# Vision tower on one core: a gated mixture's contraction split 128 + 64, earlier expert loads, and a reordered start and norm in large attention

## The chip, the cores and the metric

One core of a Trainium2 chip runs the whole program. The metric is the device time of one execution in microseconds (us); the time before is the median of three runs.

## What is computed

The input is 32 images of 3 x 96 x 96. Patches of 16 x 16 become 36 tokens per image of width 192, 1152 tokens in all. Four pairs of an attention part and a feed-forward part follow, each adding its output to the residual and normalising its input first. All of it is float32. The parts that matter here, from the reference:

```python
# large attention: 4 layers of T5 style, layers 1 and 3 with a mixture
nx = t5_layer_norm(h, ln1[i])
...
scores = jnp.einsum('bqhd,bkhd->bhqk', q, k) + bias
h = h + ctx @ attn_o[i]
nx = t5_layer_norm(h, ln2[i])
y = jax.nn.relu(nx @ ffn_wi[i]) @ ffn_wo[i]
if i in MOE_LAYERS:
    y = y + moe_ffn(nx.reshape(-1, d), gate_w[mi], moe_w1[mi], moe_w2[mi])
h = h + y
# two-layer mixture: 8 experts, 192 -> 768 -> 192, top 2
h = jax.nn.gelu(jnp.einsum('nc,ech->neh', x_flat, w1) + b1[None], approximate=False)
expert_out = jnp.einsum('neh,ehc->nec', h, w2) + b2[None]
# gated mixture: 16 experts and a shared one of twice the width, 192 -> 96 -> 192, top 4
h = jax.nn.silu(jnp.einsum('th,ehi->tei', x, gWg) + gbg) * (jnp.einsum('th,ehi->tei', x, gWu) + gbu)
out_e = jnp.einsum('tei,eih->teh', h, gWd) + gbd
moe_out = jnp.einsum('te,teh->th', c, out_e)
shared = (_silu(x @ sWg + sbg) * (x @ sWu + sbu)) @ sWd + sbd
```

(The last line joins two of the reference.)

## The kernel before

The program is a row of stages: patches and convolution, small attention (12 layers), large attention, sharp attention, a regroup from image tiles to row tiles, linear mixture, difference attention, two-layer mixture, a regroup, decay attention, a regroup, gated mixture, the end. Each stage opens its own semaphores (`stage_semaphores`, L49) and closes with a barrier of all engines, so a stage ends only when the last engine, SyncE's queue of DMA issues included, is through with its list. Within a stage each engine has its own instruction list, in the order in which the code of its block is written, and engines meet only at semaphores. SyncE issues the loads; a load's semaphore rises by 16 when it has landed. The residual stays in SBUF, in 11 tiles of 108 tokens (three images) in the image stages, and in 9 tiles of 128 tokens in the row stages. TensorE takes float32 in two passes, so the profile counts two matmuls for each that the code writes.

**Gated mixture** (`stage_gated_experts`, L3087). The shared expert is cut into two, so there are 18 experts of hidden width 96. A loop of 3 turns runs 18 steps each, one for every expert and every block of three tiles (384 tokens). In a step TensorE computes gate and up for step s and the down projection for step s − 1. The contraction over 192 channels is cut into 96 + 96: `S.xt`, the transposed input (`inner_T_gated`), has 96 partitions and two planes, and each expert's weights (`w_0`, `w_1`, one for even and one for odd experts) are 96 rows of gate, up, down and biases. Gate and up are each two matmuls (L3143) that sum in one PSUM bank, over 96 rows and 384 columns; the down projection is one per tile (L3153). ScalarE takes silu of the gate (L3166), VectorE multiplies it with up (`i_hidden`, L3222) and adds weighted outputs to the residual (L3232). Ahead of the loop `Mixture` (L2480) does what all mixtures share: small loads on SyncE (`sp_small`), transposes of the normalised input (L174) with ScalarE's copies, a router matmul (L191) over the nine tiles, and the bias term.

**Two-layer mixture** (`stage_two_layer_experts`, L2544). The weights of its eight experts live in the `Ahead` object (L2602), which is allocated ahead of the difference attention. `sp_clear` writes zeros to the DRAM rows into which tokens are scattered; `sp_load` requests for each expert w1 (97 rows: 192 channels as 96 rows of two, and a bias row, L2620) and w2 (128 rows, L2621). Before the change all of that is issued by SyncE in the difference attention (`stage_difference_attention`, L2308), behind that stage's own loads `d_qkv`, `d_wo` and `d_lambda`. VectorE's first instruction in the difference attention (L2425) reads `d_lambda`. The linear mixture (`stage_linear_experts`, L2624) comes before it and loads only its small tensors and `e_w` (L2640). In the two-layer mixture the small loads `f_router`, `f_router_bias`, `f_r_before` and `f_out_bias` come first, and the router waits for all four.

**Large attention** (`stage_large_attention`, L2057). Four layers in two pairs; the second layer of each pair has the mixture. Work runs through `Wide`, slots of four or three tiles with four PSUM banks handed round. At the start VectorE normalises three blocks of tiles twice, plainly and with the first layer's gains (L2215 on); ahead of the second normalise of block 0 it waits for `consts_in` to reach 32, which counts both `la_gains` and `la_r_before` (from `before8`). SyncE's order at the start is w_qk, gains, w_v, a store of the residual, before8, and others. Contractions over 192 channels are already cut into 128 + 64 here: L1639 is the values' 128-row part, L1643 the 64-row parts of two tiles, which sit on different halves of the array; the transposes (L1600 to L1602) put the upper 64 channels on both halves.

Within a slot `dve_wide_add` (L1990) adds the outputs that TensorE has in a bank (L1995) to the residual and frees the bank, and for each tile whose norm comes next it takes statistics (L1999), aggregates (L2001) and the mean square (L2003). GpSimd takes the inverse roots of them (`pool_wide_roots`), and `dve_wide_apply` (L2007) applies them (L2015). TensorE's output projections (L1705), next layer's queries and keys (L1612) and others wait for banks that L1995 frees. GpSimd also does the long subtraction of maxima (L1924) and multiplication by inverse sums (L1928) of the softmax. At the end of a pair the mixture's picked outputs are fetched in three groups, one for each block, added by `dve_picks` (L612, its two lines L620 and L622), and the three blocks are normalised for the next layer (the loop behind it in L2215 on), after which TensorE transposes them and starts the next pair.

## Time and profile before

| what | value |
|---|---|
| median of 3 runs | 4059.06 us (4059.05 to 4059.82) |
| profiled execution | 4065.63 us |
| its span | 4063.7 us |
| TensorE busy | 3285.9 us, 81% |
| VectorE busy | 1860.3 us, 46% |
| ScalarE busy | 1156.3 us, 28% |
| GpSimd busy | 843.4 us, 21% |
| mean granted TensorE clock | 0.894 |

In the rows below PE is TensorE, DVE VectorE, ACT ScalarE, POOL GpSimd, and SPq SyncE's queue of DMA issues. PE's busy time is a count of overlapping passes, so the distance between the starts of two groups tells more than the durations: a group that starts before the sum of start and duration of the one ahead had no wait. The profiled execution is 2 us longer than its span and 6.6 us longer than the median.

### The profile page before, as it was taken

The page shows a single profiled execution, that of the slowest core. Times are in us where ns is not written, and L with a number is a line of the kernel's source. Part 1 is how long each engine was busy: PE and PEld are TensorE (multiplying, and loading weights), DVE is VectorE, ACT ScalarE, POOL GpSimd, SP SyncE. Part 2 cuts the span into 40 slices and gives each one's busy share as a digit, 9 for nine tenths or more (in the row PEclk, how much of TensorE's full clock was granted, in tenths as well). Part 3 has the DMA queues.
Part 4 walks back from the last instruction along what each step waited for, and adds up shares of the span by engine and source line. Part 5 has one row for each costly group of instructions (what it writes and reads, how often), then busy time and mean ns, then how long its engine had stood idle before and what let it go on. Part 6 is the DMA issues. An engine that isn't in the chain of part 4 may idle for free. (4 is left out here: it accounts for less than half of the span.)

```text
span 4063.7 us, 64126 instructions
## 1 busy us (share of the span) xinstructions
PE 3285.9 (81%) x25519; PEld 2234.3 (55%) x25519; DVE 1860.3 (46%) x4444; ACT 1156.3 (28%) x2392; POOL 843.4 (21%) x1101
## 2 busy tenths in 40 slices
PE   6499999999999998599986979995968573186599
PEld 6266666666656656356664736564735452165365
DVE  1454555555555555344442335452343358323444
ACT  1134343433434343243331133331114100011111
POOL 0022222222222222123322123232103104121000
PEclk7699999999999999699997989997979685588699
DMA  3200000000000000210032020022010111111000
GB/s 124 67 12 27 29 29 20 15 24 29 29 20 21 18 29 20 72 54 18 18 88 65 19 68 18 18 59 64 19 48 1 30 44 49 41 49 53 24 18 26
DMA packets 76422, 149.90 MB, mean 37 GB/s; under 512 B 8941, under 2 KB 54255, under 8 KB 74767
## 3 DMA queue, kind: packets, MB, share of 16 engines
q1 hardware_dynamic: 69635, 133.14, 10.3%
q0 software_dynamic: 6512, 12.83, 1.0%
q8 instruction: 204, 3.34, 0.3%
q14 instruction: 71, 0.58, 0.0%
HBM read 125.07 MB, written 28.43 MB: 38 GB/s over the span
## 5 line engine op out<-in xcount | busy, mean ns | idle before, releaser
L1212 POOL TENSOR_TENSOR sa_var_eps<-sa_meanvar,sa_power 128x1 f32<-128x1 f32 x216 | 47.3, 219 | 1037.4 <-DVE sa_meanvar L1320 1036.3
L1289 DVE TENSOR_REDUCE sa_nmax<-ps 108x12 f32<-108x1296 f32 (+1 forms) x132 | 193.3, 1464 | 126.5 <-PE ps L903 126.5
L1315 DVE TENSOR_TENSOR sa_sum<-ps,sa_x 128x192 f32<-128x192 f32 x216 | 75.5, 350 | 348.6 <-PE ps L985 223.5
L985 PE MATMUL ps<-sa_w,sa_hidden_T 128*128 128x192 f32 x1296 | 227.7, 329 | 0.0
L985 PEld LDWEIGHTS ps<-sa_w,sa_hidden_T 128*128 128x128 f32 x1296 | 208.5, 190 | 3.8 <-issue 2.5
L1097 ACT ACTIVATE sa_x_T<-ps 128x256 f32<-128x256 f32 x216 | 76.6, 383 | 397.6 <-PE ps L854 392.8
L859 PE MATMUL ps<-sa_x_T,sa_qkv_a 128*128 128x384 f32 x432 | 171.9, 522 | 18.8 <-ACT sa_x_T L1097 17.7
L1924 POOL TENSOR_TENSOR la_m_experts<-la_m_experts,la_max 108x1296 f32<-108x1296 f32 x44 | 103.6, 2354 | 350.4 <-DVE la_max L1977 350.4
L859 PE MATMUL ps<-sa_x_T,sa_w_a 128*128 128x384 f32 x432 | 170.2, 510 | 6.8 <-ACT sa_hidden_T L1135 6.3
L1113 ACT ACTIVATE sa_probs_T<-ps 108x1296 f32<-108x1296 f32 (+1 forms) x132 | 160.6, 1217 | 37.1 <-PE ps L919 36.7
L1974 DVE SCALAR_TENSOR_TENSOR la_m_experts<-ps,residual_images 108x1296 f32<-108x1296 f32 x44 | 66.1, 1501 | 196.4 <-PE ps L1658 196.3
L3143 PE MATMUL ps<-inner_T_gated,i_w 96*96 96x384 f32 x432 | 150.7, 494 | 0.7 <-DVE residual_rows L2052 0.7
L519 PE MATMUL ps<-la_m_experts,hidden_T_large 96*128 x400 | 142.1, 499 | 0.7 <-DVE hidden_T_large L573 0.7
L1135 ACT ACTIVATE sa_hidden_T<-ps,sa_h_bias 128x384 f32<-128x384 f32 x216 | 113.7, 577 | 100.7 <-PE ps L862 100.3
L1214 POOL TENSOR_TENSOR sa_rstd<-sa_var_eps,sa_power 128x1 f32<-128x1 f32 x216 | 133.4, 618 | 16.9
L1985 DVE TENSOR_REDUCE la_sums<-la_m_experts 108x12 f32<-108x1296 f32 x44 | 66.1, 1503 | 153.9 <-ACT la_m_experts L1833 153.9
L562 ACT ACTIVATE la_m_experts<-ps 128x384 f32<-128x384 f32 x100 | 49.1, 491 | 303.9 <-PE ps L519 303.9
L1928 POOL TENSOR_TENSOR la_m_experts<-la_m_experts,la_sums 108x1296 f32<-108x1296 f32 x44 | 104.1, 2367 | 149.1 <-DVE la_sums L1987 149.1
L1612 PE MATMUL ps<-inner_T_large,la_w_qk 128*128 128x432 f32 (+1 forms) x288 | 119.6, 534 | 10.9 <-DVE inner_images L1995 7.4
L919 PE MATMUL ps<-sa_queries_T,sa_keys_T 32*108 32x108 f32 (+1 forms) x3168 | 108.7, 266 | 10.1 <-DVE sa_queries_T L1282 10.1
L929 PE MATMUL ps<-sa_probs_T,sa_values 108*32 108x108 f32 (+1 forms) x3168 | 100.7, 261 | 17.9 <-ACT sa_probs_T L1113 15.7
L919 PEld LDWEIGHTS ps<-sa_queries_T,sa_keys_T 32*108 32x108 f32 (+1 forms) x3168 | 86.0, 168 | 46.8 <-DVE sa_queries_T L1282 33.4
(497 smaller groups left out, 7242.2 us busy)
## 6 DMA issues: line engine op xcount, KB each, us to landing
la_m_experts<-in_b_m SPq DMA_DIRECT2D x32, 576.0 KB
sa_w<-in_a_w SPq DMA_DIRECT2D x12, 576.0 KB, 3.7
sa_qkv_a<-in_a_qkv_a SPq DMA_DIRECT2D x12, 480.0 KB, 3.4
t_taps<-in_t_taps SPq DMA_DIRECT2D x1, 5103.0 KB
la_m_block_rows_in<-in_no_rows SPq DMA_DIRECT2D x2, 2462.5 KB, 11.6
f_experts<-in_f_w SPq DMA_DIRECT2D x8, 582.0 KB
sa_w_a<-in_a_w_a SPq DMA_DIRECT2D x12, 384.0 KB
la_w_qk<-in_b_qk SPq DMA_DIRECT2D x4, 1152.0 KB, 5.1
```

Source lines behind the costliest of these rows:

```text
L519: ins = pe.matmul(S.ps[:, half, 0:FF // 2], P.xt[0:r, b % 2, kc, :], w[0:r, bass.ds(offsets[b] + c0, FF // 2)], start=kc == 0, stop=kc == 1)
L859: pe.matmul(S.ps[:, ring.bank(name), 0:SPAN], a[i], xt[:, 0, c0:c0 + SPAN], start=True, stop=False)
L919: ins = pe.matmul(S.ps[0:w, j, c * w:(c + 1) * w], kt[r, c, cols(u)], qt[r, c, cols(u)], start=True, stop=True)
L985: ins = pe.matmul(S.ps[:, ring.bank(name), 0:DIM], h1[:, c, i * ROWS:(i + 1) * ROWS], w2[:, c, :], start=c == 0, stop=c == FCH - 1)
L1113: act.activation(probs[0:w, :, 0:CHUNKS * w], S.ps[0:w, 0:LANES, 0:CHUNKS * w], ACT.Exp, scale=0.25).then_inc(p_out.sem, 1)
L1135: act.activation(h1[:, m, :], S.ps[:, ring.bank(place), 0:SPAN], ACT.Gelu, bias=h_bias[:, m:m + 1]).then_inc(ring.empty_of(place), 1)
L1214: pool.tensor_tensor(rstd[:, g:g + 1], shifted[:, g:g + 1], power[:, 1:2], ALU.pow).then_inc(rstd_out.sem, 1)
L1289: dve.tensor_reduce(out, S.ps[0:w, 0:LANES, 0:CHUNKS * w].rearrange("p j (c k) -> p j c k", c=CHUNKS), AX.X, ALU.max, negate=True).then_in ...
L1612: pe.matmul(S.ps[:, A.ring.bank(name), 0:n], a[:, i * ROWS:(i + 1) * ROWS], A.L.xt[:, 0, c0:c0 + n], start=True, stop=False)
L1924: pool.tensor_tensor(heads, heads, col, ALU.subtract).then_inc(A.lessened, 1)
L1928: pool.tensor_tensor(heads, heads, col, ALU.mult).then_inc(A.weighed, 1)
L3143: ins = pe.matmul(S.ps[0:HALF, 2 * (s % 2) + part, 0:cols], up_gate(k, kc, part), S.xt[:, kc, c0:c0 + cols], start=kc == 0, stop=kc == 1)
```

## The change

It does five things in three stages.

1. In the gated mixture the 192 channels are cut into 128 + 64. `S.xt`, the router and each expert's weights get 128 partitions. Gate and up are each one matmul over rows 0 to 127; then the 64 remaining channels of gate are contracted in rows 0 to 63 and those of up in rows 64 to 127. For that the transposes become three a tile (the upper channels once to rows 0 to 63 and once to rows 64 to 127), in a loop by tile, and the router is large attention's `pe_wide_router`.
2. The clear and experts 0 to 3 of the two-layer mixture are requested in the linear mixture, experts 4 to 7 in the difference attention. `Ahead` is allocated before the linear mixture.
3. In large attention the gains are loaded first and have a semaphore of their own; the store of the residual goes ahead of w_v; `before8` is waited for after all three blocks.
4. `dve_wide_add` does all sums of its units first, then all statistics, aggregates and mean squares.
5. `dve_picks` takes the groups to do, and each block's normalise follows its own picks.

```diff
@@ dve_picks
-def dve_picks(dve, own, S, P, turn, into):
-
-    for k, tiles in enumerate(P.groups):
+def dve_picks(dve, own, S, P, turn, into, groups=(0, 1, 2)):
+
+    for k in groups:
+        tiles = P.groups[k]
         dve.wait_ge(P.fetched[k].sem, P.fetched[k].at(turn, P.fetched[k].per))
@@ dve_wide_add
         dve.tensor_tensor(A.into[:, g, :], S.ps[0:TILE, A.ring.bank(name), 0:DIM], A.into[:, g, :],
                           ALU.add).then_inc(A.ring.empty_of(name), 1)
-        if (slot.t, kind, g) in A.normed and A.ff:
-            A.ring.emptied(dve, name)
-            dve.bn_stats(S.stats[:, g, :], A.into[:, g, :]).then_inc(own.sem, own.up())
-            dve.wait_ge(own.sem, own.n)
-            dve.bn_aggr(S.meanvar[:, g, :], S.stats[:, g, :]).then_inc(own.sem, own.up())
-            dve.wait_ge(own.sem, own.n)
-            dve.scalar_tensor_tensor(A.var_eps[:, g:g + 1], S.meanvar[:, g, 0:1], S.meanvar[:, g, 0:1], S.meanvar[:, g, 1:2],
-                                     ALU.mult, ALU.add).then_inc(A.var_out, 1)
+    if not A.ff or (slot.t, kind, slot.tiles[0]) not in A.normed:
+        return
+    for i in units:
+        g, name = slot.tiles[i], (slot.s, f"{kind}{i}")
+        A.ring.emptied(dve, name)
+        dve.bn_stats(S.stats[:, g, :], A.into[:, g, :]).then_inc(own.sem, own.up())
+    dve.wait_ge(own.sem, own.n)
+    for i in units:
+        g = slot.tiles[i]
+        dve.bn_aggr(S.meanvar[:, g, :], S.stats[:, g, :]).then_inc(own.sem, own.up())
+    dve.wait_ge(own.sem, own.n)
+    for i in units:
+        g = slot.tiles[i]
+        dve.scalar_tensor_tensor(A.var_eps[:, g:g + 1], S.meanvar[:, g, 0:1], S.meanvar[:, g, 0:1], S.meanvar[:, g, 1:2],
+                                 ALU.mult, ALU.add).then_inc(A.var_out, 1)
@@ stage_large_attention
+            sp.dma_start(gains[:, :, :], IN["b_gains"]).then_inc(gains_in, 16)
             load_qk(0)
-            sp.dma_start(gains[:, :, :], IN["b_gains"]).then_inc(consts_in, 16)
+            sp.dma_start(scratch, S.h[:, :, :]).then_inc(stored, 16)
             load_v(0)
-            sp.dma_start(scratch, S.h[:, :, :]).then_inc(stored, 16)
             sp.dma_start(R.before[:, :, :], IN["before8"][0:TILE]).then_inc(consts_in, 16)
...
                 if b == 0:
-                    dve.wait_ge(consts_in, 32)
+                    dve.wait_ge(gains_in, 16)
                 normalise(dve, own, S, BLOCKS[b], S.x, normed, 1e-6, gains[:, 0, :], root=True, done=A.x_ready.sem)
             dve_place_marks(dve, own, S, P)
+            dve.wait_ge(consts_in, 16)
             dve.wait_ge(bias_in, 16)
...
-                dve_picks(dve, own, S, P, m, S.x)
                 for b in range(3):
+                    dve_picks(dve, own, S, P, m, S.x, (b,))
                     normalise(dve, own, S, BLOCKS[b], S.x, normed, 1e-6, gains[:, 2 * t + 2, :], root=True,
@@ stage_difference_attention
-            ahead.sp_clear(sp, IN["no_rows"])
-            ahead.sp_load(sp, IN["f_w1"], IN["f_w2"], range(ahead.E))
+            ahead.sp_load(sp, IN["f_w1"], IN["f_w2"], range(ahead.E // 2, ahead.E))
@@ stage_linear_experts
             sp.dma_start(w[:, :, :, :], IN[prefix + "w"]).then_inc(loaded, 16)
+            ahead.sp_clear(sp, IN["no_rows"])
+            ahead.sp_load(sp, IN["f_w1"], IN["f_w2"], range(0, ahead.E // 2))
@@ stage_gated_experts
-        w = [sb(f"w_{k}", [HALF, 3 * DIM + 2]) for k in range(2)]
+        w = [sb(f"w_{k}", [ROWS, 3 * HALF + DIM + 2]) for k in range(2)]
...
-            X.pe_start(pe, S)
+            for g in range(S.tiles):
+                pe.wait_ge(X.x_ready.sem, X.x_ready.at(0, g + 1))
+                if g >= 2:
+                    pe.wait_ge(X.xt_out.sem, X.xt_out.at(0, g - 1))
+                pe.transpose(S.ps[:, 4 + g % 2, 0:ROWS], S.x[:, g, 0:ROWS], S.ident[:, :])
+                pe.transpose(S.ps[0:REST, 4 + g % 2, ROWS:2 * ROWS], S.x[:, g, ROWS:DIM], S.ident[:, :])
+                pe.matmul(S.ps[REST:ROWS, 4 + g % 2, ROWS:2 * ROWS], S.x[:, g, ROWS:DIM], S.ident[:, :], start=True,
+                          stop=True).then_inc(X.pe_xt.sem, 1)
+            pe.wait_ge(X.xt_out.sem, X.xt_out.at(0, S.tiles))
+            pe.wait_ge(X.small.sem, X.small.at(0, 64))
+            pe_wide_router(pe, S, R, E, X.router)
...
                         for part in range(2):
-                            for kc in range(2):
-                                ins = pe.matmul(S.ps[0:HALF, 2 * (s % 2) + part, 0:cols], up_gate(k, kc, part),
-                                                S.xt[:, kc, c0:c0 + cols], start=kc == 0, stop=kc == 1)
+                            pe.matmul(S.ps[0:HALF, 2 * (s % 2) + part, 0:cols], w[k % 2][:, part * HALF:(part + 1) * HALF],
+                                      S.xt[:, 0, c0:c0 + cols], start=True, stop=False)
+                        for part in range(2):
+                            half = slice(part * REST, (part + 1) * REST)
+                            ins = pe.matmul(S.ps[0:HALF, 2 * (s % 2) + part, 0:cols], w[k % 2][half, 2 * HALF:3 * HALF],
+                                            S.xt[half, 1, c0:c0 + cols], start=False, stop=True)
```

Three places show how rows move. First TensorE in the gated mixture's loop, before, a step's gate and up (`i_w`) and the down projection of the step ahead:

```order
L3143 MATMUL ps<-inner_T_gated,i_w 96x384 x4
L3149 REGISTER_ALU
L3152 ISA
L3153 MATMUL ps<-i_w,i_hidden 128x192
L3152 REGISTER_ALU
L3153 MATMUL ps<-i_w,i_hidden 128x192
L3152 REGISTER_ALU
L3153 MATMUL ps<-i_w,i_hidden 128x192
L3143 MATMUL ps<-inner_T_gated,i_w 96x384 x4
```

and with the change:

```order
L3160 MATMUL ps<-inner_T_gated,i_w 96x384 x2
L3164 MATMUL ps<-inner_T_gated,i_w 96x384 x2
L3170 REGISTER_ALU
L3173 ISA
L3174 MATMUL ps<-i_w,i_hidden 128x192
L3173 REGISTER_ALU
L3174 MATMUL ps<-i_w,i_hidden 128x192
L3173 REGISTER_ALU
L3174 MATMUL ps<-i_w,i_hidden 128x192
L3160 MATMUL ps<-inner_T_gated,i_w 96x384 x2
L3164 MATMUL ps<-inner_T_gated,i_w 96x384 x2
```

There are as many matmuls as before; of the four of gate and up the two at L3164 now have 64 rows each (ISA and REGISTER_ALU are the loop's and the waits' bookkeeping).

Second SyncE, from the linear mixture (`e_w`) into the difference attention (`d_qkv` on), before, where the branches are the border of the stages:

```order
L2640 DMA e_w<-in_e_w 96x3072
L2627 UNCONDITIONAL_BRANCH
L2345 UNCONDITIONAL_BRANCH
L2347 DMA d_qkv<-in_d_qkv 96x1152
L2348 DMA d_wo<-in_d_wo 96x384
L2349 DMA d_lambda<-in_d_lambda 128x32
L2615 DMA f_block_rows_in<-in_no_rows 64x9850
L2620 DMA f_experts<-in_f_w 97x1536
L2621 DMA f_experts<-in_f_w 128x1152
```

and with the change:

```order
L2649 DMA e_w<-in_e_w 96x3072
L2624 DMA f_block_rows_in<-in_no_rows 64x9850
L2629 DMA f_experts<-in_f_w 97x1536
L2630 DMA f_experts<-in_f_w 128x1152
...
L2636 UNCONDITIONAL_BRANCH
L2355 UNCONDITIONAL_BRANCH
L2357 DMA d_qkv<-in_d_qkv 96x1152
L2358 DMA d_wo<-in_d_wo 96x384
L2359 DMA d_lambda<-in_d_lambda 128x32
L2629 DMA f_experts<-in_f_w 97x1536
L2630 DMA f_experts<-in_f_w 128x1152
```

The clear and four pairs of loads (one of them shown) stand ahead of the border and of `d_qkv`, `d_wo` and `d_lambda`; four pairs stay behind them.

Third VectorE in large attention, two units of a slot whose tiles are normed next, before:

```order
L1995 TENSOR_TENSOR inner_images<-ps,inner_images 108x192
L1999 BN_STATS stats_large<-inner_images 108x6
L2001 BN_AGGR meanvar_large<-stats_large 108x2
L2003 SCALAR_TENSOR_TENSOR la_var_eps<-meanvar_large 108x1
L1995 TENSOR_TENSOR inner_images<-ps,inner_images 108x192
L1999 BN_STATS stats_large<-inner_images 108x6
L2001 BN_AGGR meanvar_large<-stats_large 108x2
L2003 SCALAR_TENSOR_TENSOR la_var_eps<-meanvar_large 108x1
```

and with the change:

```order
L1978 TENSOR_REDUCE la_max<-la_m_experts 108x12
L1996 TENSOR_TENSOR inner_images<-ps,inner_images 108x192 x2
L2003 BN_STATS stats_large<-inner_images 108x6 x2
L2007 BN_AGGR meanvar_large<-stats_large 108x2 x2
L2011 SCALAR_TENSOR_TENSOR la_var_eps<-meanvar_large 108x1 x2
L1986 TENSOR_REDUCE la_sums<-la_m_experts 108x12
```

The second sum, and so the bank that it frees, is no longer behind the first unit's statistics and mean square.

## Rows read from the trace of the kernel before

**Rows 1.** The page, part 1: busy us (share of the span) and instructions of each engine.
```profile
PE 3285.9 (81%) x25519; PEld 2234.3 (55%) x25519; DVE 1860.3 (46%) x4444; ACT 1156.3 (28%) x2392; POOL 843.4 (21%) x1101
```

**Rows 2.** Timeline, gated loop, PE and DVE: start us, us, engine, line, op, out<-in, count, [idle before <-releaser].
```profile
3872.38 2.74 PE L3143 MATMUL ps<-inner_T_gated,i_w 96*96 96x384 f32 x8
...
3874.96 1.14 PE L3153 MATMUL ps<-i_w,i_hidden 96*128 96x192 f32 x6
...
3875.94 2.74 PE L3143 MATMUL ps<-inner_T_gated,i_w 96*96 96x384 f32 x8
...
3875.78 0.61 DVE L3222 SCALAR_TENSOR_TENSOR i_hidden<-ps,i_w,i_silu 96x384 f32<-96x384 f32 x1 [1.97 <-ACT i_silu L3166]
```

**Rows 3.** Timeline, PE, large attention's values.
```profile
2435.51 1.54 PE L1639 MATMUL ps<-la_w_v,inner_T_large 128*108 128x384 f32 x4
2436.98 0.90 PE L1643 MATMUL ps<-la_w_v,inner_T_large 64*108 64x384 f32 x4
2437.81 1.54 PE L1639 MATMUL ps<-la_w_v,inner_T_large 128*108 128x384 f32 x4
```

**Rows 4.** Timeline, PE, router and transposes of gated mixture; router of large attention.
```profile
3818.67 1.86 PE L174 MATMUL ps<-identity,inner_rows 128*96 128x128 f32 x6 [2.65 <-DVE inner_rows L140]
3821.00 7.86 PE L191 MATMUL ps<-i_router,inner_T_gated 96*128 96x16 f32 x36 [0.47 <-ACT inner_T_gated L182]
...
2135.50 0.53 PE L2253 MATMUL ps<-la_gate,inner_T_large 128*108 128x8 f32 x2 [0.44 <-ACT inner_T_large L1803]
...
2136.42 0.53 PE L2253 MATMUL ps<-la_gate,inner_T_large 128*108 128x8 f32 x2
```

**Rows 5.** Timeline, SP's queue, DVE and PE, linear mixture to two-layer mixture.
```profile
3206.64 0.32 SPq L2640 DMA_DIRECT2D e_w<-in_e_w  x1
...
3310.43 0.42 DVE L283 SCALAR_TENSOR_TENSOR residual_rows<-ps,e_weights,residual_rows 128x192 f32<-128x192 f32 x1 [0.47 <-PE ps L2653]
...
3316.62 0.17 DVE L2425 TENSOR_TENSOR d_lambda<-d_lambda 128x16 f32<-128x16 f32 x1 [5.77 <-DMA d_lambda<-in_d_lambda]
...
3380.98 21.40 SPq L2621 DMA_DIRECT2D f_experts<-in_f_w  x1
...
3478.53 21.94 SPq L2621 DMA_DIRECT2D f_experts<-in_f_w  x1
...
3501.45 0.88 DVE L111 BATCH_NORM_STATS2 stats_rows<-residual_rows 128x6 f32<-128x192 f32 x3 [33.14 <-PEq L60]
...
3523.73 6.54 PE L191 MATMUL ps<-f_router,inner_T_rows 96*128 96x8 f32 x30 [7.34 <-DMA f_out_bias<-in_f_out_bias]
```

**Rows 6.** Windows: us, busy (x) of PE, PEld, DVE, ACT, POOL; PEclk, DMA share, GB/s.
```profile
3480.00:3500.00 20.00, 0.00 (x0) 0.00 (x0) 0.00 (x0) 0.00 (x0) 0.00 (x0) 0.50 0.06 26
3330.00:3420.00 90.00, 32.00 (x82) 21.74 (x82) 73.85 (x74) 9.72 (x28) 31.38 (x5) 0.59 0.13 47
1850.00:1950.00 100.00, 96.00 (x636) 61.93 (x636) 46.66 (x79) 37.03 (x78) 26.65 (x21) 1.00 0.02 7
```

**Rows 7.** Timeline, DVE, start of large attention; and the page, part 6 (count, KB, us to landing).
```profile
1707.86 1.25 DVE L140 TENSOR_SCALAR inner_images<-residual_images,meanvar_large,rstd_large 108x192 f32<-108x192 f32 x4
1717.32 1.14 DVE L111 BATCH_NORM_STATS2 stats_large<-inner_images 108x6 f32<-108x192 f32 x4 [8.22 <-DMA la_r_before<-in_before]
...
la_w_qk<-in_b_qk SPq DMA_DIRECT2D x4, 1152.0 KB, 5.1
```

**Rows 8.** Timeline, DVE, end of pair 0 in large attention.
```profile
2348.04 0.96 DVE L622 TENSOR_TENSOR inner_images<-inner_images,la_m_experts 108x768 f32<-108x768 f32 x1
...
2353.65 1.14 DVE L111 BATCH_NORM_STATS2 stats_large<-inner_images 108x6 f32<-108x192 f32 x4
```

**Rows 9.** Timeline, DVE, a norm; and line L1995: who waited for it (us, times).
```profile
1856.62 1.53 DVE L2003 SCALAR_TENSOR_TENSOR la_var_eps<-meanvar_large 108x1 f32<-108x1 f32 x1
...
  PE ps L1705: 8.5, 8
  PE ps L1612: 7.4, 12
```

More of the change, by code:

```diff
@@ L2480, with __init__ @@
 class Mixture:
[L2483 removed]
+    def __init__(self, nc, ctx, sem, S, prefix, E, outputs, bias_width=None, rows=HALF):
         def sb(name, shape):
@@ L2491, in __init__ @@
         self.R = router_buffers(nc, ctx, sem, S, prefix + "r_", E)
-        self.router = sb("router", [HALF, 2, E])
+        self.router = sb("router", [rows, 2, E])
         self.router_bias = sb("router_bias", [S.tile, bias_width or E])
@@ L2773, in allocate_sharp, with allocate_working @@
     return L
-def allocate_working(nc, ctx, S, suffix, attention=False):
+def allocate_working(nc, ctx, S, suffix, attention=False, rows=HALF):
     def sb(name, shape, dt=F32):
@@ L3282, in vit_tower @@
         with ExitStack() as late:
-            allocate_working(nc, late, W, "_gated")
+            allocate_working(nc, late, W, "_gated", rows=ROWS)
             stage_gated_experts(nc, W, IN)
```

35 lines of the change are left out of this document (20 added, 15 removed).

## The prediction

> **What bounds the kernel now.** I read the page's busy shares first: TensorE is busy for 81% of the span and VectorE for 46% [rows 1], so time is saved where TensorE's own work shrinks or where TensorE and VectorE both stand idle. Then I read the timeline, stage by stage, at each place that the diff touches. All sums are made against the profiled execution (4065.63 us); the median of the runs shown, 4059.06, lies 6.57 below it, and I carry the difference over unchanged. There are four parts, and they touch different stages, so they add.
>
> **1. Gated mixture, 128 + 64.** The loop has 54 steps (18 experts by 3 blocks). One step is 3.56 us: gate and up start at 3872.38, the down projection at 3874.96, the next step at 3875.94 [rows 2]. There is no wait between them, so TensorE sets the pace: 2.58 us are eight passes of 384 columns (0.32 each) and 0.98 the down projection. VectorE has the hidden block written at 3876.39 (3875.78 + 0.61), some 1.4 us after gate and up ended, and TensorE wants it only after the next gate and up, about 2.5 us after they ended; a step that is 0.3 shorter still leaves that hidden. The change keeps the number of passes at eight by the profile's count, four over 128 rows and four over 64 rows, and the 64-row ones of gate and up sit on different halves of the array. No row shows this step. The nearest is large attention's values, which have the same 384 columns and the same pair of halves: the full-height four take 1.47 us (2435.51 to 2436.98) and the half-height four 0.83 (2436.98 to 2437.81) [rows 3]. So the halves do run side by side: two pass-times of 0.32 and 0.19 for the change of height; the full ones are four and 0.19. That gives 2.30 for 2.58, so −0.28 a step, and over 54 steps, which all have 384 columns, **−15**. The other bound is 0: each change of height would then cost another 0.14 and eat what is saved.
> The Trainium skill, in TensorEngine Tiling (Array Packing), section Key Properties, says that changing the tiling mode, and not only the tile, drains the array; that speaks against a loop that changes height twice a step. By that rule the trace agrees: the 0.19 at each change in rows 3 is what such a drain would look like, and it is in the sum already.
> What it adds: the router. Before, 36 passes take 7.86 us for nine tiles, 0.87 a tile; large attention's 128 + 64 router needs 0.92 a tile at 108 columns (2135.50 to 2136.42) [rows 4]; scaled to 128 columns that is about 1.04, so +1.5. The transposes: two a tile become three. At 0.31 each (1.86 for six) that is +0.9 over the last block's three tiles, and two changes of height a tile (0.19 each) add 1.1; the first two blocks' are hidden behind VectorE's normalise (TensorE waited 2.65 for it) [rows 4]: +2. The weights' load grows from 222 to 247 KB per expert (96 × 578 and 128 × 482 values of 4 bytes) and has three steps, 10.7 us, to land in; hidden. **Part 1: −15 + 1.5 + 2 = −11** (rounded), bounds −15 and +4.
>
> **2. Experts requested earlier.** The SyncE queue is the place. In difference attention it issues the clear and eight experts. One expert's issue takes 24.39 us: 3380.98 to 3478.53 is four of them [rows 5]. In that stretch the DMA engines' mean share is 0.06, one of sixteen, at 26 GB/s [rows 6]: the 97-row w1 moves through one engine. The Trainium skill, in DMA: Bandwidth & Descriptors, section Why a DMA increments its semaphore by 16 and not by 1, says that a transfer uses the largest count up to 16 that divides its slowest dimension, so one engine for 97 rows; the trace agrees, with 0.06. The last issue ends at 3500.47 (3478.53 + 21.94), and the next stage can't start before: VectorE begins it at 3501.45 after 33.14 idle, so its last work ended at 3468.31 [rows 5]. The new stage's router then waits 7.34 more, until 3523.73, for the small load that stands behind the last w1 [rows 5].
> With the change the clear and four experts are issued behind e_w (3206.64). e_w and the clear (96 × 3072 and 64 × 9850 values, 1.2 and 2.5 MB) should be through at about 3222, at the 226 GB/s of a 1152 KB load in 5.1 us [rows 7]; four w1 later, 4 × 24.4, it is 3320. SyncE runs about 22 us ahead of the landing (the last issue ended at 3500.47, the last load landed about 3523), so its part of the linear mixture ends near 3298, and the stage itself at 3310.8 (3310.43 + 0.42) [rows 5]: it has 13 us to spare. What is late next is d_lambda. It landed at 3316.62 before; now it is behind the last w1's packets on that one engine, landing near 3324: **+7.3** on VectorE's chain (bounds 0, if the queue is through in time, and +12). The second four experts are issued until about 3400 and land by 3422, well ahead of 3475. So the two-layer mixture starts at 3468.31 + 7.3 + 1.7 = 3477.3 instead of 3501.45 (1.7 from a stage's last work to the next one's first is my estimate; from SyncE's last issue to VectorE's first work it is 1.0 here), −24.1; and the 7.34 at its router goes but for half a microsecond, −6.9. **Part 2: −31**, bounds −38 and −26.
>
> **3. Large attention.** (a) Gains first. VectorE waits 8.22 until 1717.32 for `before8`, fifth in the queue; it is ready at 1709.11 (1707.86 + 1.25) [rows 7]. The 729 KB of gains alone, at the front, land within the 5.1 us that 1152 KB take [rows 7], near 1709. w_qk, now second, lands some 8.3 us after the start (729 and 1152 KB at 226 GB/s), about 1712, before TensorE has its first block transposed. **−8**, bounds 0 and −8.2. `before8` is waited for later, after all three blocks, and is long there.
> (b) Picks by block. Before, the normalise of block 0 starts at 2353.65, after all picks; block 0's picks were ready at 2349.00 (2348.04 + 0.96) [rows 8]. −4.65 in pair 0, as TensorE only needs block 0 to begin; later blocks hide behind its projections. In pair 1 only a fetch's wait is saved, which I take as 0.5. **−5**, bounds −9 and 0.
> (c) Sums and statistics reordered. Today the variance (L2003, a single column) takes 1.53 at 1856.62 while GpSimd is subtracting maxima, and the second sum with TensorE's bank stands behind it [rows 9]. TensorE's waits for the sums are 8.5 in front of L1705 and 7.4 in front of L1612 [rows 9]. The reorder lets the second sum go ahead, but the third stands behind the apply (L2015), which takes 2.77 for two units because of GpSimd's next long operation, and the diff does not move that. I take a quarter of the 15.9 as regained, −4. Against it, at each pair's end the statistics of three units now come after the last sum, where two of them lay beside TensorE's work: two statistics at 0.29 (1.14 for four) [rows 7] and four small operations at 0.17 (as 3316.62) [rows 5], up to 1.3, taken as 1 a pair, +2. **−2**, bounds −16 and +3.
>
> **The sum:** −11 −31 −8 −5 −2 = **−57**. The profiled execution would be 4008.6, the median 4059.06 − 57 = **4002**.
>
> **Rivals.**
> *All of TensorE's waits come back in 3(c)* (−16 instead of −2): 3988. For it: the waits are put down to the sum. Against it: the apply holds the third sum. Chance 0.07.
> *The stall moves instead of going.* If the clear and e_w take longer, or the queue's room is smaller behind them, SyncE ends the linear mixture last, or d_lambda lands some 27 us late; then of part 2 only about −4 is left: 4029. For it: one engine carries 97.6 us of work inside a 104 us stage (3206.64 to 3310.8). Against it: the 22 us lead. Chance 0.08.
> *The halves don't run side by side here.* Their operands lie in one tile, read at different rows, as in rows 3, but with 96 output rows. Then gate and up take 8 × 0.32 + 2 × 0.19 = 2.94 instead of 2.58: +0.36 × 54 = +19 where I had −15, so 4036. Chance 0.07.
> *Slower: TensorE's clock.* Half-height passes leave half the array idle. The granted clock could fall to the lower of its two levels (1.2 instead of 2.4 GHz) in this loop, as it mostly did in the difference attention, at 0.59 with TensorE busy 32 of 90 us [rows 6]. A step would go from 3.28 to about 6.2; 54 of them are +158 against my forecast: 4160. It makes the kernel slower as soon as 20 of the 54 steps run so (57 / 2.9). Against it: the stretch 1850 to 1950, full of such pairs, was granted 1.00 with TensorE busy 96 of 100 us [rows 6], and the gated loop is as dense. Chance 0.03.
>
> **How the numbers follow.** The forecast has 0.75. Its own range adds the bounds as independent errors: some ±15 around 4002. With the first rival the low end is 3984; the high end is 4030, which takes in the queue's rival; the last two, 0.10, and about a tenth of the main case's chance stay outside. A measurement of this kernel can tell about 0.2%, 8 us, from no change: all cases but the last lie below 4051, so faster 0.96, same 0.01, slower 0.03.
>
> **What would show it.** Gated loop: steps of 3.28 with rows of four full and four half passes, 0.83 apart at the half. Two-layer mixture: VectorE's first statistics some 2 us after the difference attention's last work, where it was 33; d_lambda's wait near 13 instead of 5.77; a router with no wait for f_out_bias. Large attention: no wait for `before8`, the first statistics on inner_images right behind L140; block 0's normalise right behind its first picks; and L1996's sums in pairs, with TensorE's waits for them down by about 4 in all. I am wrong if the step is over 3.5, if SyncE is the last engine in the linear mixture, or if the difference attention's last work comes over 12 later than before, counted from the linear mixture's end.

## The result, and the profile after

The kernel with the change takes 4004.57 us (median of 4, 4004.38 to 4008.17), the kernel before 4059.44 beside it (4 runs). That is 54.9 less, a ratio of 0.986 with a 95% interval of 0.9844 to 0.9876. The forecast was 57 less, 4002. The profiled execution after took 4004.54, its span is 4002.7.

Cut at the first instruction of VectorE in each stage (or at the named place), the two traces give these lengths in us:

| stretch | before | after | difference | forecast |
|---|---|---|---|---|
| start to large attention | 1703.88 | 1702.70 | −1.2 | 0 |
| large attention, to TensorE's first transpose | 18.07 | 9.89 | −8.2 | −8 |
| two pairs, first transpose to router | 413.55, 412.31 | 413.20, 412.63 | 0.0 | −2 |
| two pairs, router to first pick | 211.55, 209.96 | 210.63, 211.05 | +0.2 | 0 |
| first pick to TensorE's transpose, pair 0 | 11.23 | 6.62 | −4.6 | −4.6 |
| first pick to the next stage, pair 1 | 26.40 | 25.93 | −0.5 | −0.5 |
| sharp attention and regroup | 197.92 | 196.97 | −0.9 | 0 |
| linear mixture to first use of `d_lambda` | 111.75 | 116.85 | +5.1 | +7.3 |
| from there to the two-layer mixture | 184.83 | 152.36 | −32.5 | −31.4 |
| two-layer mixture and regroup | 238.74 | 232.39 | −6.4 | −6.9 |
| decay attention and regroup | 65.38 | 65.24 | −0.1 | 0 |
| gated mixture, to the router | 15.43 | 17.36 | +1.9 | +2 |
| from there to the loop | 38.84 | 40.72 | +1.9 | +1.5 |
| loop and end | 203.86 | 188.16 | −15.7 | −15 |

The stretches for which the forecast had a change sum to −58.9, the span fell by 61.0, and the medians by 54.9: the profiled execution before was 6.2 above its median. Sharp attention with its regroup, which the change doesn't touch, took 193.1 to 197.9 in the fourteen traces of this study, so a single trace scatters by several us in stages that nobody changed.

The gated loop after, PE's timeline (start us, us, engine, line), and the window over most of the loop (PE, PEld, DVE, ACT, POOL busy, PEclk, DMA share, GB/s), beside [rows 2]:

```profile
3882.22 1.46 PE L3160 MATMUL ps<-inner_T_gated,i_w 128*96 128x384 f32 x4
3883.61 0.89 PE L3164 MATMUL ps<-inner_T_gated,i_w 64*96 64x384 f32 x4
3884.43 1.24 PE L3174 MATMUL ps<-i_w,i_hidden 96*128 96x192 f32 x6
3885.51 1.46 PE L3160 MATMUL ps<-inner_T_gated,i_w 128*96 128x384 f32 x4
```
```profile
3830.00:3990.00 160.00, 159.54 (x678) 87.38 (x676) 76.80 (x193) 30.22 (x50) 0.00 (x0) 1.00 0.10 25
```

A step is 3.29 (3882.22 to 3885.51) where it was 3.56: 1.39 full, 0.82 half, 1.08 down. The down projection is 0.10 longer than before; it now follows a group of another height. The granted clock is 1.00, its upper level (2.4 GHz).

The router after, one tile in 1.07 (3773.82 to 3774.89) where the forecast had 1.04 and 96 + 96 had 0.87:

```profile
3773.82 0.61 PE L2263 MATMUL ps<-i_router,inner_T_gated 128*128 128x16 f32 x2 [0.47 <-ACT inner_T_gated L3181]
3774.36 0.61 PE L2264 MATMUL ps<-i_router,inner_T_gated 64*128 64x16 f32 x2
3774.89 0.61 PE L2263 MATMUL ps<-i_router,inner_T_gated 128*128 128x16 f32 x2
```

The experts' way after, SyncE's queue, VectorE and TensorE, beside [rows 5]:

```profile
3260.84 21.87 SPq L2630 DMA_DIRECT2D f_experts<-in_f_w  x1
...
3295.18 0.42 DVE L283 SCALAR_TENSOR_TENSOR residual_rows<-ps,e_weights,residual_rows 128x192 f32<-128x192 f32 x1 [0.47 <-PE ps L2664]
3306.47 0.17 DVE L2434 TENSOR_TENSOR d_lambda<-d_lambda 128x16 f32<-128x16 f32 x1 [10.88 <-DMA d_lambda<-in_d_lambda]
...
3361.45 21.91 SPq L2630 DMA_DIRECT2D f_experts<-in_f_w  x1
...
3458.83 0.88 DVE L111 BATCH_NORM_STATS2 stats_rows<-residual_rows 128x6 f32<-128x192 f32 x3 [1.07 <-PEq L60]
...
3474.25 7.85 PE L191 MATMUL ps<-f_router,inner_T_rows 96*128 96x8 f32 x36 [0.47 <-ACT inner_T_rows L182]
```

SyncE's last issue in the linear mixture ends at 3282.7, 12.9 before the stage's last work at 3295.6. VectorE's wait for `d_lambda` has grown from 5.77 to 10.88. In the difference attention SyncE is through at 3383.4, and the two-layer mixture starts 1.07 after the last work instead of 33.14. Its router has no DMA ahead of it any more.

Large attention after, VectorE at the start and at the end of pair 0, beside [rows 7, 8]: statistics right behind L140 with no wait, and right behind the first block's picks.

```profile
1706.67 1.25 DVE L140 TENSOR_SCALAR inner_images<-residual_images,meanvar_large,rstd_large 108x192 f32<-108x192 f32 x4
1707.95 1.14 DVE L111 BATCH_NORM_STATS2 stats_large<-inner_images 108x6 f32<-108x192 f32 x4
...
2337.41 0.96 DVE L623 TENSOR_TENSOR inner_images<-inner_images,la_m_experts 108x768 f32<-108x768 f32 x1
2338.41 1.14 DVE L111 BATCH_NORM_STATS2 stats_large<-inner_images 108x6 f32<-108x192 f32 x4
```

And who waited for the sums (L1996 after, L1995 before) in us and times, beside [rows 9]:

```profile
  PE ps L1613: 13.9, 8
  PE ps L1640: 8.4, 4
...
  PE ps L1601: 1.3, 1
```

The waits in front of the output projections (L1705 before, 8.5) are gone, but those in front of the queries and keys (L1613, L1612 before) have grown from 7.4 to 13.9, and those in front of the values (L1640) are 8.4. Before, there were these besides the two of [rows 9]:

```profile
  PE ps L1639: 5.1, 6
  PE ps L1730: 2.7, 4
```

That is 23.7 in 30 waits before and 23.6 in 13 waits after: the same idle time in fewer and longer pieces. It isn't the same cost, as the lengths of the units show (*Sums alone*, below).

### The profile page after: what moved, and what is told of

Read it like the earlier page. It is cut to its first block and busy times, and to the rows that moved or that the text cites. A ratio compares the mean times of both kernels' runs of the same rounds, so it can differ in the third digit from the quotient of the medians.

```text
span 4002.7 us, 64158 instructions
## 1 busy us (share of the span) xinstructions
PE 3271.9 (82%) x25537; PEld 2206.2 (55%) x25537; DVE 1833.2 (46%) x4444; ACT 1154.6 (29%) x2392; POOL 841.7 (21%) x1101
## 5 line engine op out<-in xcount | busy, mean ns | idle before, releaser
L1136 ACT ACTIVATE sa_hidden_T<-ps,sa_h_bias 128x384 f32<-128x384 f32 x216 | 113.5, 576 | 100.9 <-PE ps L863 100.4
L1613 PE MATMUL ps<-inner_T_large,la_w_qk 128*128 128x432 f32 (+1 forms) x288 | 118.4, 534 | 17.2 <-DVE inner_images L1996 13.9
L930 PE MATMUL ps<-sa_probs_T,sa_values 108*32 108x108 f32 (+1 forms) x3168 | 100.2, 260 | 17.9 <-ACT sa_probs_T L1114 15.7
L860 PEld LDWEIGHTS ps<-sa_x_T,sa_qkv_a 128*128 128x128 f32 x432 | 75.6, 195 | 66.0 <-issue 31.7
L920 PEld LDWEIGHTS ps<-sa_queries_T,sa_keys_T 32*108 32x108 f32 (+1 forms) x3168 | 85.7, 167 | 46.8 <-DVE sa_queries_T L1283 33.7
```

Of the source, the lines that this page charges most:

```text
L860: pe.matmul(S.ps[:, ring.bank(name), 0:SPAN], a[i], xt[:, 0, c0:c0 + SPAN], start=True, stop=False)
L920: ins = pe.matmul(S.ps[0:w, j, c * w:(c + 1) * w], kt[r, c, cols(u)], qt[r, c, cols(u)], start=True, stop=True)
L930: ins = pe.matmul(S.ps[j * LANE:(j + 1) * LANE, ring.bank(name), c * w:(c + 1) * w], v[0:w, u, c * LANES + j, :], probs[0:w, j, c * w:(c + ...
L1136: act.activation(h1[:, m, :], S.ps[:, ring.bank(place), 0:SPAN], ACT.Gelu, bias=h_bias[:, m:m + 1]).then_inc(ring.empty_of(place), 1)
L1613: pe.matmul(S.ps[:, A.ring.bank(name), 0:n], a[:, i * ROWS:(i + 1) * ROWS], A.L.xt[:, 0, c0:c0 + n], start=True, stop=False)
```

## The experiments

Times are medians; "against before" is against the kernel before, run beside on the same chip. On those chips the kernel before had medians of 4061.25 to 4062.47 and single runs from 4057.5 to 4072, so a difference of a few us is read from the lengths of the stretches in the traces rather than from the totals.

**Parts alone.** Each is the kernel before with one part of the diff shown ahead.

*Gated mixture alone* (all of `stage_gated_experts`, `rows=` and the weights' layout):

> The kernel before with the gated mixture's 128 + 64 alone. Theory (the sum's first part, confirmed by the loop's rows of the whole change): 54 steps 0.28 shorter, -15, router and transposes +3.5, so about -11.5 against the kernel before: 4047.9. Rival (the gain comes in part from the earlier parts, for instance by a clock that is higher after them): less than -8. Steps should be 3.28 to 3.29.

Measured: 4049.97 (11 runs), 12.0 less than before, ratio 0.9974 (0.9965 to 0.9983). Its trace has the same three lengths in the gated mixture as the whole change within 0.6 (17.37, 40.72, 187.64). The theory holds.

*Experts alone* (the clear and experts 0 to 3 in the linear mixture):

> The kernel before with the earlier request of the two-layer mixture's experts alone. Theory: VectorE's 33.14 idle at the start of the two-layer mixture falls to about 1, the router's wait of 7.34 to 0.5, and d_lambda comes some 5 later (10.9 instead of 5.8): -34 in all, 4025.5. Rival (the traces' stage times are those of a disturbed profile before, and the true gain is that of my sum): -31 or less.

Measured: 4026.89, 35.1 less, ratio 0.9916 (0.9903 to 0.993). Linear mixture to `d_lambda` 116.10, then 152.64, two-layer mixture 232.09: together 34.5 less than in the kernel before. The theory holds, and the −31 of my sum was 3 to 4 short.

*Start alone* (gains first, own semaphore, store ahead of w_v):

> The kernel before with large attention's gains first, their own semaphore and the store ahead of w_v alone. Theory: the wait of 8.22 goes and nothing takes its place: -8.2, 4051.2. Rival (the later landing of w_qk or w_v takes some back further on in the first layer): -3 to -6.

Measured: 4055.05 (11 runs), 6.9 less, ratio 0.9983 (0.9974 to 0.9992). The stretch to the first transpose is 10.21 where it was 18.07, and the first layer behind it shows no new wait: from the first transpose to the router 411.98 (before 413.55). The total can't tell −8 from −6; the trace says −7.9.

*Only the semaphore*, the queue's order as before:

```diff
             load_qk(0)
-            sp.dma_start(gains[:, :, :], IN["b_gains"]).then_inc(consts_in, 16)
+            sp.dma_start(gains[:, :, :], IN["b_gains"]).then_inc(gains_in, 16)
...
-                    dve.wait_ge(consts_in, 32)
+                    dve.wait_ge(gains_in, 16)
```

> The kernel before, with only the semaphore: the gains stay second in the queue, behind w_qk, but VectorE waits for them alone, and for before8 after all three blocks. Theory: the gains land 8.3 after the queue's start (1881 KB at 226 GB/s), near 1712.3 of the trace before, so of the 8.22 wait some 3 stay. Rival (the order matters for most of it): over 6 stay.

Measured: 4054.87 (a single run). VectorE in its trace:

```profile
1709.22 1.14 DVE L111 BATCH_NORM_STATS2 stats_large<-inner_images 108x6 f32<-108x192 f32 x4 [3.92 <-DMA la_gains<-in_b_gains]
```

3.92 of 8.22 stay. So over half of the gain (4.3) is the separate semaphore, the rest (3.9) the place at the head of the queue. Some 3 were expected to stay.

*Sums alone* (`dve_wide_add`):

> The kernel before with dve_wide_add reordered alone. Theory after reading the trace of the whole change: TensorE's waits only move to other places, since the bank of the third sum and the applies set them, so -1 to +1. My forecast was -2. Rival: the waits of 15.9 come back, -16.

Measured: 4067.43 (11 runs), 5.5 more, ratio 1.0008 (0.9999 to 1.0017). *The whole change with the sums as they were*:

> The whole change with dve_wide_add as it was before. Theory (from the traces of four kernels with the reorder and six without it): the reorder gathers short waits of TensorE into one of about 2.6 us behind which the granted clock falls now and then, and puts the statistics behind the last sum at each pair's end, so undoing it makes the kernel 2 to 5 faster than the whole change: first transposes to router 413.3 and 412.6 in the two pairs where the whole change had 413.2 to 416.4 and 412.6 to 414.1. Rival (my forecast, the reorder gains 2): 2 slower.

Measured: 4005.88 (4 runs; 4061.79 before), ratio 0.9861 (0.9846 to 0.9876), where the whole change had 0.986. So undoing it gave nothing that can be told. The two stretches from the first transpose to the router together are 824.4 to 827.7 (mean 826.0) in seven traces without the reorder and 825.8 to 830.6 (mean 829.2) in four with it; those from the router to the first pick 422.3 and 421.1 in the mean. The best reading is +2 for the reorder, with the total unable to exclude 0 or +5. My −2 is not seen.

The traces say where it went. A pair of layers works through 22 units, one for each tile and layer, counted here from 0; a unit's length is the time from the start of the previous unit's scores on TensorE (L1658, after the change L1659) to the start of its own. Units 5 to 20 in us, in both pairs of the seven traces without the reorder and of the four with it (the whole change, sums alone, after_rows_split, gated_same_rows):

| units | without | with |
|---|---|---|
| 6 and 17, each | 15.67 | 15.08 |
| 8 | 20.44 | 20.01 |
| 10 | 16.03 | 15.62 |
| 13 and 14 together | 30.46 | 30.47 once, 32.1 six times, 33.3 once |
| 15 | 21.60 | 21.60 four times, 23.20, 24.39, 24.41, 24.49 |
| the other nine | | the same within 0.01 |

So the reorder does regain 2.0 a pair, 4.0 in all, the same in every trace. Unit 6 of pair 0 is an example. Before, and with the whole change:

```profile
1825.58 4.12 PE L1705 MATMUL ps<-la_w_o,la_m_experts 128*108 128x192 f32 x24 [0.76 <-DVE inner_images L1995]
...
1831.47 0.81 PE L1612 MATMUL ps<-inner_T_large,la_w_qk 128*128 128x324 f32 x2 [0.51 <-DVE inner_images L1995]
1832.61 0.81 PE L1612 MATMUL ps<-inner_T_large,la_w_qk 128*128 128x324 f32 x2 [0.32 <-DVE inner_images L1995]
```
```profile
1814.43 4.07 PE L1706 MATMUL ps<-la_w_o,la_m_experts 128*108 128x192 f32 x24
...
1821.24 1.36 PE L1613 MATMUL ps<-inner_T_large,la_w_qk 128*128 128x324 f32 x4 [1.49 <-DVE inner_images L1996]
```

Three waits of 1.59 became one of 1.49. The 0.76 in front of the output projection is not won: the queries and keys still start 13.15 (now 13.14) after the previous unit's scores (1818.32, now 1808.10), held by the third sum behind the apply. What is won is the stop at the fourth sum, which had the third one's statistics ahead of it: from the start of L1612 to L1615 it was 1.88 (to 1833.35) and is 1.29 (to 1822.53), and the unit is 0.59 shorter. In units 13 and 15 nothing is won: 0.76 and 1.53 became one wait of 2.51, 0.67 and 1.69 one of 2.60.

What takes the gain back is the granted clock. It fell to its lower level in units 13 to 15, behind the longest of the merged waits, in all four kernels with the reorder and in none of the seven without it. In the whole change that costs 1.6 (pair 1) and 2.8 (pair 0), 4.4 in all, in each of the other three kernels some 6.1. From unit 20 to the router the reorder costs 0.3 and 1.7 in the mean of the traces, 2.0 together.

**What holds the experts' loads.** w1 of each expert as two loads:

```diff
-            sp.dma_start(self.w[0:w1.shape[1], at:at + 2 * FF], w1[e]).then_inc(self.loaded, 16)
+            rows = w1.shape[1]
+            if rows == HALF + 1:
+                sp.dma_start(self.w[HALF:rows, at:at + 2 * FF], w1[e][HALF:rows]).then_inc(self.loaded, 16)
+                rows = HALF
+            sp.dma_start(self.w[0:rows, at:at + 2 * FF], w1[e][0:rows]).then_inc(self.loaded, 16)
```

In the kernel before, with the semaphore's total raised by the new loads and nothing else changed (experts still asked for in the difference attention):

> The kernel before, all eight experts still requested in the difference attention, but w1 of each as two loads, 96 rows and the bias row. Theory: what held SyncE's queue is the one DMA engine that the 97-row load goes through; with 96 rows the load is spread, the eight experts land in some 30 us, SyncE is done long before the stage's last work, and both the 33.14 idle and the router's wait of 7.34 go while d_lambda's wait stays at 5.8: -39 against the kernel before, more than the earlier request alone (-34). Rival: the queue is held by the number of loads or of bytes, not by the 97 rows: then 0.

Measured: 4022.42, 38.8 less, ratio 0.9909 (0.9893 to 0.9926). Its trace: the queue's last load, the window over the loads, `d_lambda`, and the start of the two-layer mixture.

```profile
3328.60 0.46 SPq L2625 DMA_DIRECT2D f_experts<-in_f_w  x1
```
```profile
3308.00:3332.00 24.00, 12.55 (x42) 7.80 (x42) 15.66 (x71) 4.33 (x12) 0.00 (x0) 0.59 1.01 271
```
```profile
3309.36 0.17 DVE L2425 TENSOR_TENSOR d_lambda<-d_lambda 128x16 f32<-128x16 f32 x1 [5.71 <-DMA d_lambda<-in_d_lambda]
...
3461.87 0.88 DVE L111 BATCH_NORM_STATS2 stats_rows<-residual_rows 128x6 f32<-128x192 f32 x3 [1.07 <-PEq L60]
```

All eight experts are issued within 23 us of `d_lambda`'s request (before: 187), at 271 GB/s and with all sixteen engines busy, where the 97-row loads had 0.06 and 26 GB/s [rows 6]. The Trainium skill (DMA: Bandwidth & Descriptors, Why a DMA increments its semaphore by 16 and not by 1) says that a transfer uses the largest count up to 16 that divides its slowest dimension, which makes one engine for 97 rows and sixteen for 96, and this pair of windows agrees. The bytes are the same and the loads are more, so the rival is out: the stall was the row count. The three stretches from the linear mixture to the end of the two-layer mixture's regroup are 496.9 here and 500.8 with the experts' earlier request, so this one edit does 3.9 more than the move of four experts; the totals' intervals overlap and can't tell.

Together with the whole change:

> The whole change, and w1 as 96 rows and the bias row. Theory: d_lambda is no longer behind w1's packets on one engine, its wait falls from 10.9 to about 5.8 or less, nothing else moves: -5 against the whole change, 3999 to 4000 where the whole change has 4004.6 (some 60 below the kernel before). Rival: d_lambda's time is that of its own transfer behind d_qkv, and stays: 0.

Measured: 4000.63, ratio 0.985 (0.9834 to 0.9867), 60.6 less than before (the whole change: 54.9). The totals' intervals overlap, so the trace has to say it. `d_lambda`'s wait is 6.81 instead of 10.88, where 5.8 or less was expected:

```profile
3306.14 0.18 DVE L2434 TENSOR_TENSOR d_lambda<-d_lambda 128x16 f32<-128x16 f32 x1 [6.81 <-DMA d_lambda<-in_d_lambda]
```

**Do the half-height passes run side by side?**

Here the last 64 channels of gate and of up are both contracted in rows 0 to 63 (up with gate's weights for them).

```diff
-                            half = slice(part * REST, (part + 1) * REST)
+                            half = slice(0, REST)
```

> The whole change, with the last 64 channels of both gate and up taken from rows 0 to 63 (up is then contracted with gate's weights for them, a wrong value at the same cost). Theory: the 0.82 for four half-height passes comes from their running side by side on two halves of the array; on the same rows they follow one another, 4 x 0.32 + 0.19 = 1.47, so the step goes from 3.29 to 3.93 and the kernel gets 0.65 x 54 = 35 slower than the whole change, 20 slower than 96 + 96. Rival (64-row passes are cheaper by themselves): no change of the step.

Measured: 4041.76, ratio 0.9951 (0.9934 to 0.9967). Its loop:

```profile
3902.84 1.46 PE L3160 MATMUL ps<-inner_T_gated,i_w 128*96 128x384 f32 x4
3904.23 1.53 PE L3164 MATMUL ps<-inner_T_gated,i_w 64*96 64x384 f32 x4
3905.69 1.24 PE L3174 MATMUL ps<-i_w,i_hidden 96*128 96x192 f32 x6
3906.77 1.46 PE L3160 MATMUL ps<-inner_T_gated,i_w 128*96 128x384 f32 x4
```

The half-height four take 1.46 (3904.23 to 3905.69) instead of 0.82, the step 3.93, the loop 224.27 instead of 188.16: +36. The gain rests on the two halves of the array; with the same rows the split would lose 20 to 96 + 96. It also prices the change of height: 1.46 is four passes of 0.32 and 0.18.

**Where TensorE's waits for the sums went.** In the whole change, the timeline of VectorE and TensorE at one of the places, and the window behind the wait:

```profile
1984.32 2.77 DVE L2023 SCALAR_TENSOR_TENSOR la_normed_and_more<-inner_images,rstd_large,la_gains 108x192 f32<-108x192 f32 x2
1987.01 0.34 DVE L1996 TENSOR_TENSOR inner_images<-ps,inner_images 108x192 f32<-108x192 f32 x1
```
```profile
1987.41 1.61 PE L1640 MATMUL ps<-la_w_v,inner_T_large 128*108 128x384 f32 x2 [2.60 <-DVE inner_images L1996]
```
```profile
1988.00:1992.00 4.00, 4.00 (x9) 1.26 (x8) 0.64 (x2) 0.87 (x2) 0.74 (x2) 0.50 0.00 0
```

TensorE waits 2.60 for a third sum that stands behind the 2.77 of an apply. In the kernel before, the same place has a wait of 0.67 for the second sum and one of 1.69 for the third:

```profile
1993.10 2.20 PE L1730 MATMUL ps<-la_w,hidden_T_large 128*108 128x192 f32 x12 [0.67 <-DVE inner_images L1995]
...
1999.08 0.90 PE L1639 MATMUL ps<-la_w_v,inner_T_large 128*108 128x384 f32 x2 [1.69 <-DVE inner_images L1995]
```

And behind the long wait the granted clock was 0.50, its lower level (1.2 GHz), for 4 us; this is unit 15 of pair 0, 24.39 long for 21.60. The sum waited for is one of feed-forward outputs. The sums of the projections have the same pattern four times a pair, with waits of 1.49 (three) and 2.51 in front of L1613. There the third sum is moved ahead of the apply, in the whole change:

```diff
-    if p and A.ff:
-        dve_wide_apply(dve, S, A, p, "y", (0, 1), gains[:, 2 * p.t + 1, :])
     if p:
         dve_wide_add(dve, own, S, A, p, "y", range(2, p.n))
     if p and A.ff:
+        dve_wide_apply(dve, S, A, p, "y", (0, 1), gains[:, 2 * p.t + 1, :])
         dve_wide_apply(dve, S, A, p, "y", range(2, p.n), gains[:, 2 * p.t + 1, :])
```

> The whole change, and the sum and the statistics of a slot's third and fourth tile moved ahead of the apply of the first two (projection outputs only). Theory: the third sum is held by the apply, which waits for GpSimd and takes 2.8; with the sum ahead of it TensorE's wait of about 2.6 in front of the values falls to under 1, the clock stays at its upper level, and from the twelfth unit of a pair on TensorE is some 2 earlier: 3 to 6 faster than the whole change over two pairs. Rival: the apply is then late, and TensorE waits for its rows (the transposes of the normed tiles) as long: 0. Or the roots come later since GpSimd's order is the same: slower.

Measured: 3980.37, ratio 0.9796 (0.9783 to 0.9809), 81.4 less than before and some 25 less than the whole change, where 3 to 6 were expected. Who waited for the sums:

```profile
  PE ps L1640: 8.4, 4
  PEld ps L1640: 6.5, 2
  PEld ps L1613: 0.9, 2
```

The 13.9 in front of the queries and keys is gone. The two stretches from the first transpose to the router are 400.69 and 403.27, 12.5 and 9.4 shorter than in the whole change, 21.9 together; the rest of the difference of the totals is mostly the untouched sharp attention (193.12 for 196.97). My expectation took the place wrongly (it named the values; the moved sum is the one in front of the queries and keys) and counted one such wait a pair, where there are four. Of the 21.9, 13.9 are these eight waits. Another 4.1 are waits of TensorE in the pairs' last slots, in front of the first transposes of normed tiles (L1601), which the whole change has and this kernel hasn't: 1.32 until 2087.47, 1.26 until 2713.63 and 1.56 until 2716.56. And 2.1 lie between the last unit and the router (38.1 and 38.9, now 37.4 and 37.6). Most of the 1.8 left is the clock: its falls in units 13 to 15 cost 4.4 in the whole change's trace and 2.9 in this one.

With the statistics of a pair's last three tiles one by one again:

```diff
+def dve_wide_add_each(dve, own, S, A, slot, kind, units):
+
+    for i in units:
+        dve_wide_add(dve, own, S, A, slot, kind, (i,))
...
-                dve_wide_add(dve, own, S, A, end, "y", (0, 1, 2))
+                dve_wide_add_each(dve, own, S, A, end, "y", (0, 1, 2))
```

> As sum_before_apply, and at a pair's end the three tiles one after the other again, each with its statistics behind its sum. Theory: the pair's end gets back what the reorder put there, 0.9 to 1.8 a pair (unit 21 to the router 38.5 in the whole change, 37.3 in the kernel before), so 2 to 3 faster than sum_before_apply. Rival: the end is set by GpSimd's roots, which are computed once for all three: 0.

Measured: 3982.87 (3980.37 for the one without), ratio 0.9802 (0.9789 to 0.9816). From the last unit to the router 36.0 and 36.8 where sum_before_apply had 37.4 and 37.6: −1.3 and −0.8, as expected in place and nearly in size. In the total, where 2 to 3 less were expected and 2.5 more were measured, it doesn't show; in its trace unit 15 of pair 0 has a fall of the granted clock that sum_before_apply's trace hasn't (23.04 for 21.60).

**All of it**: the last sums of the feed-forward outputs ahead of their apply as well, the tail, and w1's rows:

```diff
     if p and A.ff:
-        dve_wide_apply(dve, S, A, p, "f", (0, 1), gains[:, 2 * p.t + 2, :])
         dve_wide_add(dve, own, S, A, p, "f", range(2, p.n))
+        dve_wide_apply(dve, S, A, p, "f", (0, 1), gains[:, 2 * p.t + 2, :])
         dve_wide_apply(dve, S, A, p, "f", range(2, p.n), gains[:, 2 * p.t + 2, :])
```

> As sums_and_tail, with the last sums of the feed-forward outputs moved ahead of their apply too, and w1 as 96 rows and the bias row. Theory: in sum_before_apply TensorE's waits for L1996 in front of the queries and keys (13.9 in 8 times) are gone and those in front of the values (8.4 in 4 times, two of 1.58 and two of 2.61) stay, and these belong to the feed-forward outputs, whose last sum still stands behind an apply; moving it takes them away, -8, and w1's rows -5, so near 3968 where sum_before_apply had 3980. Rival: this apply frees rows that TensorE turns next, so the wait moves there: -5 only, 3976.

Measured: 3962.11 (3961.05 to 3968.06), ratio 0.9756 (0.9743 to 0.977), 100.4 less than the kernel before and some 45 less than the change; 3968 was expected. No TensorE matmul waits for a sum any more:

```profile
  PEld ps L1640: 1.0, 2
  PEld ps L1613: 0.9, 2
```

The pairs' stretches are 394.45 and 395.95, another 6.2 and 7.3 less. In units 5 to 20 the granted clock never fell in its trace (unit 15 is 18.86 in both pairs).

## Why the prediction held

- *Part 1, −11*: −11.9 in the traces, −12.0 alone. The loop gave 15.7 (forecast 15): the terms were read from a row of the same shape [rows 3], and its first step is 0.9 shorter besides (4.33 for 5.22). Transposes +1.9 (forecast +2), router +1.9 (+1.5; scaling 0.92 from 108 to 128 columns gives 1.09 and not the 1.04 of the sum, and 1.07 was measured). The down projection's extra 0.10 a step was not in the sum, and it was luck that the full passes took 1.39 where the sum had 1.47. By [rows 2] TensorE wants the hidden block 3.56 after gate and up ended, not 2.5, so VectorE had more room than I wrote. The rival that the halves don't run side by side was priced at +34 over the forecast, and the kernel that doesn't let them is +36 over the change in the loop.
- *Part 2, −31*: −33.7 in the traces, −35.1 alone. The mechanism is shown from two sides: four experts earlier, and the rows split, each take away the idle time of 33. Two terms were too careful: `d_lambda` came 5.1 later, not 7.3, and the next stage starts 1.07 after the last work, not 1.7. SyncE's spare time in the linear mixture was 12.9 for a forecast of 13. The rival of the stall that moves is out.
- *Part 3a, −8*: −8.2. *3b, −5*: −5.1. Both are waits with nothing late behind them. No run has 3b alone; the stretch from the first pick to TensorE's transpose is 11.2 to 11.6 in the seven kernels without it and 6.6 in the seven with it.
- *Part 3c, −2*: this step failed; the traces have 0.0, and +2 in the mean of the kernels with the reorder. What failed first is a term that I put at nothing: the reorder merges short waits into longer ones, behind these the granted clock falls, and that took back 4.4 in the whole change and some 6.1 in the three other kernels. The −4 came out in size, −4.0 in units 5 to 20, but not for my reason, which is luck: I let the second sum's earlier start be kept, and TensorE, let go earlier there, only arrives earlier at the third sum and waits; what was won in unit 6 is the stop at the fourth. The price at the pairs' ends, +2, is +2.0 in the mean (+0.5 in the one trace of the whole change). My rival on the clock looked only at the gated loop. The sign that I named, TensorE's waits for the sums down by about 4, was the wrong one: they are 23.7 and 23.6. In 23.7 are two waits of 1.95 in the pairs' last slots, and what stands there now waits mostly for an apply, which this count leaves out. My range, −16 to +3, holds what was measured. The rival that all 16 come back is out for this change. The third sum is indeed held by the apply, and the two kernels that move the sums ahead of it show that the waits were to be had, at another instruction.
- *The clock's rival*: the gated loop was granted 1.00.

In the traces these stretches give −58.9 for a forecast of −57; the errors of −0.9 in part 1 and −2.7 in part 2 and of +2 in part 3c partly cancel, which is luck. The medians' −54.9 is smaller because the profiled execution before was 6.2 above its median. No trace shows which stretches that concerns: the untouched ones account for some 2 of it at most.

## What to carry to other kernels

When a wait is removed, follow the waiting engine to its next wait for the same partner: if something that the change leaves alone holds that one, most of the idle time only moves, and the larger gain is at the later place (21.9 in the two pairs here, where the reorder's own places gave 4.0). Measure such a change by the time from one unit to the next and not by the sum of waits, and look at the granted clock behind the longest wait that it makes. Read a DMA's row count beside its engine share: a stall of the whole queue here was one bias row too many, and splitting it off did as much as starting the loads a stage earlier. Statistics and applies can follow sums that free a bank another engine waits for; here the two kernels with the sums ahead of the applies gained most.

## What the runs showed that I had not expected

- Merging short waits is not neutral for TensorE. At 1987.41 a wait of 2.60 was followed by 4 us at a granted clock of 0.50, while 0.67 and 1.69 at the same place before left it at 1.00. It is not certain either. The whole change has four waits of 2.5 to 2.6; the 4 us behind them were granted 1.00 (from 1957), 0.50 (1988), 0.57 (2587) and 1.00 (2619). In the kernel with the sum ahead of the apply the two that are left had 1.00 (1982) and 0.50 (2599). Of the twenty such waits in the six kernels that have them, fourteen were followed by a fall, and none of the waits of 1.5 to 1.7 in units 5 to 20 was. A fall costs 1.4 to 2.9 us, which is most of the scatter of the pairs' stretches in the kernels with the reorder. What decides it is not shown.
- A change from 64 rows back to 96 costs too: the down projection behind the half-height passes took 1.08 for 0.98.
